# Attention outputs finished by other engines: query tiles regrouped, output turned contiguously, its halves made on GpSimd

## The edit

A head step's four query tiles are now runs of 128 tokens (tile by tile in `q2`), with a stride of 4 elements in a weight load instead of 16. The output transposition writes contiguously. ScalarE divides the four PSUM tiles into a new fp32 buffer `o_f`; GpSimd copies it to the high half and subtracts for the low half; VectorE only transposes. The next head's values wait for ScalarE alone. Each of the three moves of query rows becomes two DMAs.

```diff
-            act.append((t + -0.7, "out_hi", b, j))
-            dve.append((t + 0.58, "out_lo", b, j))
-            dve.append((t + 1.6, "turn_o", b, j))
+            act.append((t + -0.7, "out_up", b, j))
+            pool.append((t + 1.0, "out_halves", b, j))
+            dve.append((t + 3.0, "turn_o", b, j))
...
-        ("q2", [P, 2, 2, G, T], F16),
+        ("q2", [P, 2, 2, TT, G, P], F16),
...
+        ("o_f", [P, TT, HD], F32),
...
-        kv, first = j // G, j % G + G * t
-        return q2[0:HD, kv % 2, half, :, :].rearrange("p g (i s) -> p s (g i)", s=4 * TT)[:, first, :]
+        kv, first = divmod(j, G)
+        return q2[0:HD, kv % 2, half, t, :, :].rearrange("p g (i s) -> p s (g i)", s=G)[:, first, :]
...
             for c in range(QC):
-                sp.dma_start(q2[32 * c:32 * c + 32, kv % 2, :, G - 1, :], q2[HD:P, kv % 2, :, c, :]).then_inc(
-                    q_moved, EV)
+                for h in range(2):
+                    sp.dma_start(q2[32 * c:32 * c + 32, kv % 2, h, :, G - 1, :], q2[HD:P, kv % 2, h, :, c, :]).then_inc(
+                        q_moved, EV)
...
+        def out_halves(b, j):
+
+            n, f = head(b, j), o_f[:].rearrange("p t (c i) -> p t c i", c=QC)
+            pool.wait_ge(o_up, n + 1)
+            if n:
+                pool.wait_ge(o_turned, n)
+            nc.gpsimd.tensor_copy(out_half(0), f).then_inc(o_hi_s, 1)
+            pool.wait_ge(o_hi_s, n + 1)
+            nc.gpsimd.tensor_tensor(out_half(1), f, out_half(0), ALU.subtract).then_inc(o_lo_s, 1)
...
                 if head(b, j):
-                    pe.wait_ge(o_lo_s, head(b, j))
+                    pe.wait_ge(o_up, head(b, j))
...
             if head(b, j):
-                act.wait_ge(o_turned, head(b, j))
+                act.wait_ge(o_lo_s, head(b, j))
             for t in range(TT):
-                ins = nc.scalar.activation(out_part(t, 0), out_sums(t), ACT.Copy, scale=inverse(b, j, t))
-            ins.then_inc(o_hi_s, 1)
+                ins = nc.scalar.activation(o_f[:, t, :], out_sum(t), ACT.Copy, scale=inverse(b, j, t))
+            ins.then_inc(o_up, 1)
...
-        def out_lo(b, j):
-            dve.wait_ge(o_hi_s, head(b, j) + 1)
-            for t in range(TT):
-                ins = nc.vector.scalar_tensor_tensor(out_part(t, 1), out_sums(t), inverse(b, j, t), out_part(t, 0),
-                                                     ALU.mult, ALU.subtract)
-            ins.then_inc(o_lo_s, 1)
-
...
-            nc.vector.transpose(o2[:, kv % 2, t, :, :].rearrange("p c (i k) -> p c k i", k=TT),
-                                o_nat[:].rearrange("p h c k i -> p (h c) k i")).then_inc(o_turned, 1)
+            nc.vector.transpose(o2[:, kv % 2, t, :, :], o_nat[:].rearrange("p h c k i -> p (h c) (k i)")).then_inc(
+                o_turned, 1)
```

More of the change, by code:

```diff
@@ L435 @@
 ACT_ORDER, DVE_ORDER, POOL_ORDER, SP_ORDER = engine_events()
-HEAD_STEPS = [(what, a[0] * H + a[1]) for _, what, *a in DVE_ORDER if what in ("invert", "out_lo")]
-assert all(HEAD_STEPS.index(("out_lo", h)) < HEAD_STEPS.index(("invert", h + NI)) for h in range(B * H - NI))
+HEAD_STEPS = [(what, a[0] * H + a[1]) for _, what, *a in DVE_ORDER if what in ("invert", "turn_o")]
+assert all(HEAD_STEPS.index(("turn_o", h)) < HEAD_STEPS.index(("invert", h + NI)) for h in range(B * H - NI))
 def splits_before(n, slot):
@@ L556, in attention_phase @@
     w_first, w_first_in, x2_out = kept.w_first, kept.w_first_in, kept.x2_out
-    (xc, xh, xnT, wq2, w_in, w_int, w_t, v_hi, v_lo, q2, k2, p_f, p_nat, pT, x_acc, wo2, o2, o_nat, stats, small) = tensors
+    (xc, xh, xnT, wq2, w_in, w_int, w_t, v_hi, v_lo, q2, k2, p_f, p_nat, pT, x_acc, wo2, o2, o_nat, o_f, stats, small) = tensors
     xnT_hi, xnT_lo = xnT[:, 0:KD, :], xnT[:, KD:2 * KD, :]
@@ L613, in attention_phase @@
     inv_done = sem("inv_done")
+    o_up = sem("o_up")
     o_hi_s = sem("o_hi_s")
@@ L660, in tile, with by_tile, out_half @@
         return head(b, j) * TT + t
+    def by_tile(bank):
+        return bank[:].rearrange("p (t q) -> p t q", t=TT)
     def queries(j, t, half):
-        kv, first = j // G, j % G + G * t
-        return q2[0:HD, kv % 2, half, :, :].rearrange("p g (i s) -> p s (g i)", s=4 * TT)[:, first, :]
-    def out_part(t, half):
-        return o_nat[:, half, :, t, :]
+        kv, first = divmod(j, G)
+        return q2[0:HD, kv % 2, half, t, :, :].rearrange("p g (i s) -> p s (g i)", s=G)[:, first, :]
+    def out_half(half):
+        return o_nat[:, half, :, :, :].rearrange("p c t i -> p t c i")
     def out_sum(t):
         return ps_o[:, t * HD:(t + 1) * HD]
-    def out_sums(t):
-        return out_sum(t).rearrange("p (c i) -> p c i", c=QC)
     def inverse(b, j, t):
@@ L918, in chances_lo @@
             nc.gpsimd.tensor_tensor(h[:, S:S + C], f[:, T:S], h[:, T:S], ALU.subtract).then_inc(p_low, 1)
-        run = {"power": power, "tokens_lo": tokens_lo, "context_lo": context_lo, "low": chances_lo,
+        def out_halves(b, j):
[6 more added lines that the diff above has]
+            nc.gpsimd.tensor_tensor(out_half(1), f, out_half(0), ALU.subtract).then_inc(o_lo_s, 1)
+        run = {"power": power, "out_halves": out_halves, "tokens_lo": tokens_lo, "context_lo": context_lo, "low": chances_lo,
                **ffn["gpsimd"](pool)}
@@ L1023, in score_tile @@
             if j % G == 0 and t == 0:
-                pe.wait_ge(q_moved, (b * KV + kv + 1) * QC * EV)
+                pe.wait_ge(q_moved, (b * KV + kv + 1) * 2 * QC * EV)
                 if kv == G - 1:
@@ L1116, in evac @@
             elif u[0] == "Q":
-                nc.scalar.activation(q2[:, u[1] % 2, 0, u[2], :], bank(use)[:], ACT.Copy,
+                nc.scalar.activation(q2[:, u[1] % 2, 0, :, u[2], :], by_tile(bank(use)), ACT.Copy,
                                      scale=DOWN * SCALE).then_inc(ev_hi, 1)
@@ L1151, in chances_hi, with out_up @@
             nc.scalar.activation(p_nat[:, t % NN, 0:S], p_f[:, tile(b, j, t) % NF, :], ACT.Copy).then_inc(p_high, 1)
-        def out_hi(b, j):
+        def out_up(b, j):
             act.wait_ge(inv_done, head(b, j) + 1)
@@ L1177, in context_hi @@
             nc.scalar.activation(xnT_hi[:, :, T + i * C:S + i * C], context_tile(b, i), ACT.Copy).then_inc(ctx_hi, 1)
-        run = {"split": w_split, "lift": lift, "evac": evac, "exp": chances, "high": chances_hi, "out_hi": out_hi,
+        run = {"split": w_split, "lift": lift, "evac": evac, "exp": chances, "high": chances_hi, "out_up": out_up,
                "tokens_hi": tokens_hi, "context_hi": context_hi}
@@ L1258, in evac @@
                 _, kv, q = u
-                nc.vector.scalar_tensor_tensor(q2[:, kv % 2, 1, q, :], bank(use)[:], DOWN * SCALE,
-                                               q2[:, kv % 2, 0, q, :], ALU.mult, ALU.subtract).then_inc(ev_lo, 1)
+                nc.vector.scalar_tensor_tensor(q2[:, kv % 2, 1, :, q, :], by_tile(bank(use)), DOWN * SCALE,
+                                               q2[:, kv % 2, 0, :, q, :], ALU.mult, ALU.subtract).then_inc(ev_lo, 1)
             else:
@@ L1352, in vector @@
         run = {"split": w_split, "stats": norm_stats, "norm": norm_tokens, "evac": evac, "max": row_max,
-               "invert": invert, "out_lo": out_lo, "turn_o": turn_o, "scale": tile_scale, "round": round_off, "turn": turn, "add": add_out,
+               "invert": invert, "turn_o": turn_o, "scale": tile_scale, "round": round_off, "turn": turn, "add": add_out,
                **ffn["vector"](dve)}
```

## The program it belongs to

```python
x = x + _L0_xattn_ref(_layernorm(x), ctx_4096, Wq, Wk, Wv, Wo)      # 4 x 512 x 1024, context 4 x 64
x = x + _L0_ffn_ref(_layernorm(x), w_gate, w_up, w_down)            # fake-quantized linears
# attention: B, Q, D = batch, 512, 1024; H, KV, HD = 16, 4, 96; keys and values of context and tokens
hidden = jnp.concatenate([context, latents], axis=1)                # 64 + 512 rows
scores = jnp.einsum('bkgqd,bksd->bkgqs', q, k) * scale
attn = jax.nn.softmax(scores.astype(jnp.float32), axis=-1)
out = jnp.einsum('bkgqs,bksd->bkgqd', attn, v)
return out.reshape(...) @ Wo.T
```

## Baseline

| what | us |
|---|---|
| median of 3 runs | 1571.35 (1570.66 to 1579.55) |
| profiled execution, time / span | 1571.32 / 1569.6 |
| TensorE busy | 1473.8 (94%) |
| VectorE busy | 1243.2 (79%) |
| ScalarE busy | 674.1 (43%) |
| GpSimd busy | 445.6 (28%) |
| TensorE / VectorE busy from 40 to 1160 us | 1043.8 / 845.9 |
| mean granted clock of TensorE | 0.977 |

### Its profile

One profiled execution on the slowest core, in us unless ns is written; L12 is line 12 of the kernel. 1 busy time (PEld: TensorE's weight loads), 2 busy tenths in 40 slices (PEclk: granted clock), 3 DMA queues, 4 the chain that ended last, 5 costly groups with the idle time before them and its releaser, 6 DMA issues.

```text
span 1569.6 us, 29324 instructions
## 1 busy us (share of the span) xinstructions
PE 1473.8 (94%) x10695; PEld 896.7 (57%) x10695; DVE 1243.2 (79%) x2337; ACT 674.1 (43%) x1358; POOL 445.6 (28%) x587
## 2 busy tenths in 40 slices
PE   5989989999998999999899898989899999999999
PEld 3656656766555766665586565655344444444444
DVE  6346985778788677878778786987599999999996
ACT  4356664655556555555565545653111111111111
POOL 3144553334346333335533333443000000000000
PEclk9989999999999999999999999999999999999999
DMA  9299998869999986999976999899973323333233
GB/s 268 68 248 194 266 242 184 221 146 236 291 264 233 199 189 128 225 316 221 234 174 169 213 252 295 168 275 226 305 174 86 98 77 89 106 85 97 79 75 102
DMA packets 482310, 295.08 MB, mean 188 GB/s; under 512 B 405085, under 2 KB 440465, under 8 KB 480529
## 3 DMA queue, kind: packets, MB, share of 16 engines
q1 hardware_dynamic: 482193, 293.53, 77.3%
HBM read 143.13 MB, written 46.69 MB: 121 GB/s over the span
## 4 chain that ended last, share of the span: by engine, by line
PE 64%; SPq 13%; DVE 11%; DMA 6%; issue 4%; ACT 1%; POOL 1%; DVEq 0%; ACTq 0%
PE ps_s L1623 17%; PE ps_g L1668 9%; PE ps_g L939 8%; PE ps_g L941 8%; PE ps_g L940 8%; SPq L822 7%; PE ps_s L1035 7%; SPq L802 2%; PE ps_o L1051 2%; PE ps_o L1052 2%; DVE small L1270 2%; PE ps_o L1054 1%; DVE o L1291 1%; DVE w_t L1336 1%; DVE small L1305 1%
## 5 line engine op out<-in xcount | busy, mean ns | idle before, releaser
L917 POOL TENSOR_TENSOR p_nat<-p_f,p_nat 128x512 f16<-128x512 f32 x256 | 304.2, 1188 | 605.3 <-ACT p_nat L1151 604.5
L1140 ACT ACTIVATE p_f<-ps_s,small 128x576 f32<-128x576 f32 x256 | 189.5, 740 | 285.7 <-DVE small L1272 284.6
L1270 DVE TENSOR_REDUCE small<-ps_s 128x1 f32<-128x576 f32 x256 | 189.8, 741 | 146.5 <-PE ps_s L1035 145.9
L1035 PE MATMUL ps_s<-k,q 96*128 96x288 f16 x1536 | 238.7, 293 | 43.5 <-ACT p_f L1140 27.2
L1035 PEld LDWEIGHTS ps_s<-k,q 96*128 96x128 f16 x1536 | 192.7, 146 | 85.7 <-ACT p_f L1140 37.7
L1623 PE MATMUL ps_s<-w_gu_sb,xT 128*128 128x512 bf16 (+1 forms) x1152 | 229.0, 359 | 8.4 <-DMA w_gu_sb<-gu_q 4.4
L1693 ACT ACTIVATE g_sb<-g_sb,sx 128x512 f32<-128x512 f32 (+1 forms) x128 | 74.5, 582 | 368.5 <-DVE g_sb L1760 326.2
L1151 ACT ACTIVATE p_nat<-p_f 128x576 f16<-128x576 f32 x256 | 174.9, 684 | 56.3 <-DMA pT<-p_nat 50.6
L1623 PEld LDWEIGHTS ps_s<-w_gu_sb,xT 128*128 128x128 bf16 x1152 | 112.9, 98 | 121.9 <-DVE g_sb L1760 8.6
L939 PE MATMUL ps_g<-xnT,wq 128*128 128x512 f16 x384 | 150.1, 391 | 12.5 <-DMA xnT<-xh 9.5
L939 PE MATMUL ps_g<-wo,o 128*128 128x512 f16 x384 | 149.4, 389 | 6.1 <-DVE x_acc L1349 5.6
(11 more groups left out here) (123 smaller groups left out, 2450.6 us busy)
## 6 DMA issues: line engine op xcount, KB each, us to landing
w_in<-w_gu SPq DMA_DIRECT2D x40, 512.0 KB, 4.5
wq<-wq_c SPq DMA_DIRECT2D x36, 512.0 KB, 4.5
wo<-wo_c SPq DMA_DIRECT2D x24, 768.0 KB, 5.8
gu_q<-w_t SPq DMA_DIRECT2D x44, 256.0 KB, 4.5
w_in<-w_dn SPq DMA_DIRECT2D x8, 1376.0 KB, 8.3
x_ln<-x SPq DMA_DIRECT2D x17, 512.0 KB, 3.5
x_acc<-x SPq DMA_DIRECT2D x4, 2048.0 KB, 9.2
x<-x_acc SPq DMA_DIRECT2D x8, 1024.0 KB, 8.3
```

The costliest lines, as they stand in the source:

```text
L917: nc.gpsimd.tensor_tensor(h[:, S + C:2 * S], f[:, 0:T], h[:, 0:T], ALU.subtract)
L1035: mm = nc.tensor.matmul(o[:, c * 512:c * 512 + S // 2], l, k2[0:HD, hl, kv, c * (S // 2):(c + 1) * (S // 2)], start=(i == 0), stop=(i == 2))
L1140: nc.scalar.activation(p_f[:, n % NF, :].rearrange("p (h c) -> p h c", h=2), scores(t), ACT.Exp, bias=neg_max[:, j % 2, t:t + 1], accum_ou ...
L1270: nc.vector.tensor_reduce(top, scores(t), AX.XY, ALU.max, negate=True).then_inc(mx_raw, 1)
```

## Measured

The kernel needs nearly the same time, 0.33% less.

The changed kernel took 1568.2 us (median of 12 runs, 1562.7 to 1572.7) against 1573.1 us for the kernel before (12 runs, 1567.4 to 1579.6): ratio 0.9967, 95% interval 0.9953 to 0.9981. That is 5 us less, where 15 were forecast. The profiled execution took 1562.7 us (span 1561.0), the shortest of its twelve.

The account below looks back on a forecast made before the run. TensorE was taken to set the pace in attention. Exponential waits 15 us shorter, loads 5, stores and adds perhaps 1, less 5 for moves: 1571 - 16 = 1555 us; predicted 1556 us, range 1540 to 1573 us.

Parts of the forecast that it names:

- VectorE's load: Attention output work: VectorE loses about 120 of 846 us, 58 us of it by a transposition of 1.0 us instead of 1914 ns.
- GpSimd's part: A copy and a subtraction of 384 elements a head, about 1.8 us, 115 us in all, into 605 us of idle time.
- What that load is worth: TensorE's score tiles wait about 15 us less for the exponential; earlier stores and adds give perhaps 1 us.
- The bound of 76 us: In attention, 40 to 1160 us, TensorE is busy 1043.8 of 1120 us, so unblocking it wins at most some 76 us.
- Denser weight loads: In the six score matmuls of a tile, loads may give 0.02 us a tile, 5 us in all.
- The query moves: Six issues of 599 ns instead of three come 1.8 us later at four places where scores wait; 5 us added.
- The rival that halves made by GpSimd come late: Late halves hold VectorE's list before the next row maxima, about 0.3 us a head, 19 us: 1585 us; no separate chance.

## Review

### Why the prediction was right in direction and wrong in two of its steps

The forecast was 1556 us, 15 us less than before; measured were 1568.2 us, 4.9 us less. The main cause of the small gain is that two effects stand against each other: relieving VectorE made the kernel 17 to 19 us faster, and splitting each query move in two made it 11 to 14 us slower. They were measured from both ends: with the relief first the kernel before became 17.0 us faster, and the split then cost 11.3 us; with the split first it became 13.7 us slower, and the relief then won 19.4 us. In both ways the first step includes the new layout of the query rows with its denser weight loads, so 11.3 and 19.4 us are the two effects by themselves. If the loads gave their 3 to 5 us in the second way too, the split cost some 17 to 19 us beside VectorE's old work (an estimate): the two effects are not independent and do not simply add. Both ways end 5.7 us below the kernel before as it ran beside these runs.

| VectorE's output work | moves a group | median us | score tiles wait for moves / exponentials, us | TensorE busy / idle, us | clock |
|---|---|---|---|---|---|
| old (kernel before) | 3 | 1573.9 | 15.8 / 27.2 | 1473.8 / 95.8 | 0.977 |
| old | 6 | 1587.6 | 24.6 / 35.2 | 1472.4 / 114.8 | 0.977 |
| new (the changed kernel) | 6 | 1568.2 | 19.5 / 31.2 | 1465.2 / 95.8 | 0.978 |
| new | 3 | 1556.9 | 15.4 / 27.8 | 1459.7 / 90.2 | 0.983 |
| new | 12 | 1622.3 | 49.7 / 41.8 | 1481.7 / 143.5 | 0.962 |

(A group is four heads with the same keys, and its moves are counted as DMA issues. Waits from 40 to 1160 us, TensorE's busy time, its idle time, which is the span less the busy time, and its mean granted clock are those of each kernel's one profiled execution, which lies up to 5.5 us off the median. The first row alone reads score weights with a stride of 16 elements, the others with 4, and moves query rows in runs of 1,024 bytes, the others in runs of 256. What the shorter runs cost by themselves no run shows; a move of 64 KB landed after 2.9 us in the kernel before and after 3.0 us in the new kernel with three moves. The first median is that of the runs beside the second and fourth row; it was 1573.1 us beside the changed kernel.)

1. **VectorE's load: right.** About 120 us less were forecast, of them 58 us in the transposition, which was to take 1.0 us; it was 114 us less, and the transposition fell from 1914 to 974 ns. GpSimd's part was forecast at 115 us and took 95 (61.2 for the subtraction, 34.2 for the copy).

2. **What that load is worth: the size about right, the path wrong.** 15 us were forecast as a shorter wait of score tiles for the exponential, and 1 us elsewhere. In the changed kernel that wait is longer than before, 31.2 against 27.2 us. With six moves a group in both kernels, putting VectorE's old work back made the kernel 19.4 us slower (1587.6 against 1568.2 us); TensorE's idle time rose by 19.0 us, of which only 4.0 were in the wait for the exponential, 5.1 in the wait for moves, and 5.2 in projections' waits for VectorE's adds (7.1 against 1.9). With three moves in both, the new work with its denser loads was 17.0 us faster (1556.9 against 1573.9 us), where 16 and 5 for the loads had been forecast; there the wait for the exponential did not fall at all (27.8 against 27.2 us). That the sum for the relief came near is therefore in part luck. The bound of 76 us that the forecast put on the gain took TensorE's busy time as fixed; but of the 19.7 us between these two profiles 14.1 are in the busy time.

3. **Denser weight loads: 5 us were forecast, 3 to 5 measured.** With the loads alone back at the old stride the changed kernel took 1571.0 us, and the 95% intervals of the two kernels' ratios to the kernel before overlap a little. A load took 146 ns again instead of 114.

4. **The query moves: this step failed, and it decided the outcome.** Three issues of 0.6 us more were put at 1.8 us in the four places where scores wait for a move, and booked with 5 us. Going back to three issues, with the same bytes in packets of the same size, brought 11.3 us (1556.9 against 1568.2 us), and cutting them to twelve cost 54 us more (1622.3 us). The forecast looked only at the waits named after the moves, and those did grow by about what it had booked: 4.1 us from three moves to six. What it put at nothing is the rest: the waits for exponentials grew by 3.4 us, and TensorE's busy time by 5.5 us, as its mean granted clock fell from 0.983 to 0.978. In all its idle time grew by 5.6 us, since other waits fell by some 2 us.

The issues stand in one list with the transposing transfers of the chances, and those come later behind them, also where no score waits for a move. In the traces of the new work, an issue of such a transfer began on average 2.88 us after GpSimd had finished its data with three moves, 3.07 us with six and 4.17 us with twelve. ScalarE's waits for the landing, at its copy that uses the chances' buffer again, go the same way (kernel before, then the new work with three, six and twelve moves; total, times, longest):

```profile
ACT p_nat L1151 <- DMA pT<-p_nat: 50.6, 25, 5.3
```

```profile
ACT p_nat L1163 <- DMA pT<-p_nat: 61.8, 30, 5.4
```

```profile
ACT p_nat L1164 <- DMA pT<-p_nat: 65.5, 27, 6.6
```

```profile
ACT p_nat L1165 <- DMA pT<-p_nat: 100.2, 36, 10.7
```

From three moves to six this wait grew by only 3.7 us, from six to twelve by 34.7. So the path through the list is plain at twelve moves and small at six, where it cannot be said to carry all of the 11.3 us. ScalarE works in order, so an exponential behind that copy is late too, and the next score tile waits for it: with twelve moves the waits for moves rose by 30.2 us over the changed kernel, and those for exponentials by 10.6 us as well.

The forecast without its term for the moves was a gain of 21 us; three moves gave 17.0 us. The 4 us between them are the smaller part of the miss.

The Trainium skill's page "DMA: Bandwidth & Descriptors", under "Rules for kernel authors", says that many small transfers should be joined, and that below 64 KB most of the price is overhead. These runs agree in direction: a move of three carries 32 rows of 2 KB, 64 KB, one of six 32 KB, one of twelve 16 KB, and the time was 1556.9, 1568.2 and 1622.3 us for the same bytes.

**The rival that halves made by GpSimd come late** and hold VectorE's list was given 1585 us. It did not happen: VectorE's turn waited 30.8 us for GpSimd, in the place of 29.7 us for ScalarE, and the new work won 19.4 us on the whole.

**Open.** How TensorE's busy time divides is not settled. The mean clocks of 0.983 and 0.978 make about 53 and 69 us at the lower of its two levels (an estimate from the clock and the span of each profile), which can cost up to 8 us; but short stalls count as busy too, since matmuls' ends are modelled. Whether the other order of halves and tiles in the kernel with three moves adds something was not tested alone. Nor is it settled why going from six moves to twelve cost almost five times as much as going from three to six: 96 issues more of 0.6 us are 58 us, nearly all of which appeared in the time, whereas of the 29 us from three to six only 11.3 us did.

### What to carry to other kernels

Price an extra DMA by everything that stands behind it in its engine's list, not only by who waits for the data: here the chain of waits showed the moves in front of transposing transfers that fed quite another buffer, and three issues a group that lengthened the waits named after them by 4.1 us cost 11.3 us. When a change trades a busy engine's time for more issues in another queue, look at how full that queue is first, and lay out the buffer so that the same bytes go in as few issues as before. A small net result can be two large effects; one part alone, in both directions, tells them apart. Check a forecast gain in the wait that it named as well as in the time: here the time came near while that wait did not fall.

### What the runs showed of the hardware

- The same 32-by-32 block transposition of 128x768 fp16 took 1914 ns with a write stride of 4 elements and 974 ns with a contiguous write.
- A weight load of 96x128 fp16 took 146 ns with a stride of 16 elements and 114 ns with a stride of 4. Contiguous loads of 128x128 took 98 to 99 ns. The time beside it moved by 3 to 5 us for 1,536 loads. The Trainium skill's page "SBUF — State Buffer", under "Door 1: The DMA port swizzle", says that consecutive accesses to one 16-byte line of SBUF run at full bandwidth and that each access to a new line is penalized. A stride of 16 fp16 elements touches a new line at each element and one of 4 every second one; the direction agrees, 146 against 114 ns. The page asks for at least two accesses in a line, which a stride of 4 has; the load still took 114 ns there and 98 to 99 ns contiguously, on 128 rows instead of 96.
- Time at the lower clock, 1.2 GHz instead of 2.4, comes with long waits. In the changed kernel TensorE waited 7.4 us for query moves before the score tile at 118.70 us. The granted clock was 0.50 from 118 to 119 us and 1.00 from 122.3 to 125 us. Six score matmuls took 1.63 us on the chain at the lower level and 0.74 at the higher, and a projection's matmul 0.43 and 0.22 us of it:

```profile
118.70 1.63 PE ps_s L1048 x6
120.33 0.43 PE ps_g L952
...
122.46 0.22 PE ps_g L952
...
123.76 0.74 PE ps_s L1048 x6
127.09 0.74 PE ps_s L1048 x6
```

With twelve moves the mean granted clock was 0.962, against 0.978 with six and 0.983 with three: part of what a wait costs is paid after it has ended.
